# Moving the split of the first expert's weights ahead of the attention tiles, and the head norm's weights and residual from GpSimd to VectorE

**Trace summary.** One profiled execution on the slowest core, in us unless ns is written; L12 is line 12 of the kernel. 1 busy time (PEld: TensorE's weight loads), 2 busy tenths in 40 slices (PEclk: granted clock), 3 DMA queues, 4 the chain that ended last, 5 costly groups with the idle time before them and its releaser, 6 DMA issues.

```text
span 773.2 us, 14041 instructions
## 1 busy us (share of the span) xinstructions
PE 655.6 (85%) x3876; PEld 528.1 (68%) x3877; DVE 422.3 (55%) x1242; ACT 245.2 (32%) x486; POOL 286.3 (37%) x196
## 2 busy tenths in 40 slices
PE   6999979999578888630589999999999999999960
PEld 2556648888346656530478888888888888888850
DVE  3577575566456857875245554555455554555534
ACT  2443432121369443212122424223242232422214
POOL 7000010001012646768501383817565165751122
PEclk9997879999769757755799999999999999999995
DMA  8100009000400005123411115151515115111126
GB/s 290 23 0 2 0 1 218 1 1 1 170 2 2 28 0 205 70 103 132 175 52 28 27 27 190 27 190 27 190 28 186 31 27 190 28 28 29 27 27 217
DMA packets 37332, 58.01 MB, mean 75 GB/s; under 512 B 13360, under 2 KB 33456, under 8 KB 36016
## 3 DMA queue, kind: packets, MB, share of 16 engines
q1 hardware_dynamic: 24528, 43.01, 16.1%
q0 software_dynamic: 7008, 9.25, 7.1%
q10 hardware_dynamic: 5760, 5.33, 2.6%
HBM read 42.81 MB, written 14.76 MB: 74 GB/s over the span
## 4 chain that ended last, share of the span: by engine, by line
PE 69%; DVE 10%; POOL 5%; issue 5%; ACT 5%; DMA 4%; SPq 1%; POOLq 0%; DVEq 0%; ACTq 0%
PE bank L2007 25%; PE bank L2027 12%; PE bank L1662 6%; PE bank L1784 4%; PE bank L2017 4%; POOL experts_w L773 3%; PE bank L1672 2%; PE bank L1769 2%; PE bank L1772 2%; DMA region<-slots 2%; PE bank L1926 1%; PE bank L1929 1%; PE bank L1993 1%; PE bank L1887 1%; POOL small L660 1%
## 5 line engine op out<-in xcount | busy, mean ns | idle before, releaser
L2007 PE MATMUL bank<-experts_w,experts_x 128*128 x912 | 230.0, 401 | 4.0 <-POOL experts_w L773 2.3
L2007 PEld LDWEIGHTS bank<-experts_w,experts_x 128*128 128x128 f32 x912 | 166.6, 189 | 40.1 <-issue 5.2
L1594 DVE TENSOR_TENSOR region<-region,bank 128x512 f32<-128x512 f32 x76 | 52.3, 688 | 173.7 <-ACT region L1019 173.7
L784 POOL DMA_INDIRECT total<-region,rid x38 | 59.0, 1554 | 197.5 <-DVE region L1608 150.3
L2027 PE MATMUL bank<-experts_w 128*128 x912 | 127.6, 289 | 1.8 <-DVE experts_w L1598 1.1
L1019 ACT ACTIVATE region<-bank 128x512 f32<-128x512 f32 x76 | 45.4, 598 | 249.5 <-PE bank L2007 249.5
L2027 PEld LDWEIGHTS bank<-experts_w 128*128 128x128 f32 x912 | 113.7, 191 | 2.2 <-issue 2.2
L773 POOL TENSOR_TENSOR experts_w<-wstage,experts_w 128x3072 f32 x12 | 83.4, 6952 | 0.4
L660 POOL TENSOR_TENSOR small<-small 128x4 f32<-128x4 f32 (+4 forms) x18 | 25.3, 1409 | 136.0 <-DVE small L1213 101.6
L1662 PE MATMUL bank<-xcol,region 128*128 128x512 f32 x128 | 59.5, 625 | 7.2 <-DMA xcol<-in_xT 7.2
L1598 DVE TENSOR_TENSOR experts_w<-bank,experts_w 128x512 fp32r<-128x512 f32 x76 | 51.9, 683 | 1.4 <-issue 1.4
(11 more groups left out here) (318 smaller groups left out, 982.0 us busy)
## 6 DMA issues: line engine op xcount, KB each, us to landing
wstage<-in_w_exp SPq DMA_DIRECT2D x8, 3072.0 KB, 10.7
region<-slots ACTq DMA_DIRECT2D x40, 130.0 KB, 2.1
xcol<-in_xT SPq DMA_DIRECT2D x4, 512.0 KB, 7.2
xtok<-in_x SPq DMA_DIRECT2D x1, 2048.0 KB, 12.9
region<-in_ctxT SPq DMA_DIRECT2D x1, 2048.0 KB, 8.0
region<-in_ctx SPq DMA_DIRECT2D x4, 512.0 KB, 9.1
region<-total SPq DMA_DIRECT2D x4, 512.0 KB, 5.8
out<-region SPq DMA_DIRECT2D x4, 512.0 KB, 2.9
```

Source lines behind the costliest of these rows:

```text
L784: pool.indirect_dma_start(out=total, out_offset=bass.IndirectOffsetOnAxis(ap=rid[:, s:s + 1], axis=0), in_=yout[:, s], in_offset=None, com ...
L1594: dve.tensor_tensor(hmid[:, u], gsil[:, u], bank[2 * u + 1][:, :], ALU.mult).then_inc(mid_done, 1)
L2007: mm = pe.matmul(bank[2 * u + m][:, :], (xTh, xTl)[a][:, s, k, :], moving(off, w, m * KD * F + k * F + u * HALF, HALF), start=(k == 0 and ...
```

**Starting point.**

- time, median of 3 runs: 776.49 us (776.02 to 777.57)
- the profiled execution's own time: 774.68 us, span 773.2 us
- busy over the span: PE 85%, PEld 68%, DVE 55%, POOL 37%, ACT 32%
- chain that ended last: PE 69%, DVE 10%, POOL 5%, issue 5%, ACT 5%, DMA 4%
- mean granted TensorE clock: 0.893 of full speed
- load of a set of expert weights into `wstage`: 3072 KB, 10.7 us to landing

**Task.**

```python
x = _layernorm(x + scan(x))
# attention, 4 heads of 64, per batch:
h = einsum('bnst,bntd->bnsd', C / (normalizer + 1e-6), vh)
mean = h.mean(-1, keepdims=True); var = h.var(-1, keepdims=True)
hn = (h - mean) * rsqrt(var + 1e-6) * outnorm_weight   # norm over each head
x = _layernorm(x + hn)
# experts: top 2 of 8 by sparse mixer routing
logits = x @ gate_w
mult, sel = _sparse_mixer_routing(logits)
h = silu(x @ w1[e]) * (x @ w3[e])
x = _layernorm(x + sum_e(w[e] * (h @ w2[e])))
```

**Patch.** ScalarE copies five of the six high parts in the gate chain, behind the logarithm and ahead of the evacuation of the transposed maxima, and the sixth right behind that; nothing of it is left in the loop over tiles. GpSimd makes all six low parts in one row, behind its first three weighted keys and ahead of the first head norm. VectorE multiplies by the norm's weights and adds the residual for batches 0 to 2, right behind its own `head_apply`, as it did already for the last batch; GpSimd has only the powers and the scatters left there.

```diff
-            def head_weights(u):
-                pool.wait_ge(heads_done, u + 1)
-                first, n = UNITS[u]
-                rows = hbuf[:, first % NQ:first % NQ + n].rearrange("p q h d -> p q (h d)")
-                here = xtok[:, first:first + n, 0:D]
-                link(pool.tensor_tensor(rows, rows, bc(onw[:, :], 1, [P, n, D]), ALU.mult))
-                pool.tensor_tensor(here, here, rows, ALU.add).then_inc(resid_done, 1)
...
-            rsqrt(NQ * H)
-            head_weights(0)
-            rsqrt(NQ)
             pool.wait_ge(w_hi, 1)
-            low_weights(0, 2)
-            rsqrt(NQ * H)
-            head_weights(1)
-            low_weights(2, 2)
-            rsqrt(NQ)
-            low_weights(4, 2)
+            low_weights(0, WPARTS)
             pool.wait_ge(w_lo, WPARTS)
             pool.sem_inc(w_ready, 1)
+            rsqrt(NQ * H)
+            rsqrt(NQ)
+            rsqrt(NQ * H)
+            rsqrt(NQ)
             scatter(range(0, 1), 0)
             rsqrt(NQ * H)
-            head_weights(2)
             scatter(range(1, 3), 0)
...
             act.activation(lfa, lfb, ACT.Ln, bias=1.0).then_inc(gexp_done, 1)
+            def high_weights(some):
+                for n in some:
+                    part = slice(n * WPART, (n + 1) * WPART)
+                    ins = act.copy(hi_of(slot_at[0])[:, part], wstage[:, part])
+                    ins.then_inc(w_part if n < WPARTS - 1 else w_hi, 1)
+            act.wait_ge(w_loaded, 16)
+            high_weights(range(WPARTS - 1))
             wait_filled(act, "mT")
             drain("mT", act.copy(mS, ps("mT")[:, :].rearrange("p (q b n) -> p q b n", q=NQ, b=B)))
+            high_weights(range(WPARTS - 1, WPARTS))
             act.wait_ge(args_done, 1)
...
-                if SPLIT_HI <= i < SPLIT_HI + WPARTS:
-                    if i == SPLIT_HI:
-                        act.wait_ge(w_loaded, 16)
-                    part = slice((i - SPLIT_HI) * WPART, (i - SPLIT_HI + 1) * WPART)
-                    ins = act.copy(hi_of(slot_at[0])[:, part], wstage[:, part])
-                    ins.then_inc(w_part if i < SPLIT_HI + WPARTS - 1 else w_hi, 1)
...
                 if b and c == 0:
                     head_apply(b - 1)
+                    head_weights(b - 1)
```

More of the change, by code:

```diff
@@ L383, in decoder_kernel @@
         WPART = WCOLS // WPARTS
-        SPLIT_HI, SPLIT_LO = 0, 6
         ACT_PART = 2 * WCOLS // 3
```

**After the run.** The edit cost 0.86% of the run time.

| | before | after |
|---|---|---|
| time, median (lowest to highest) | 774.47 us (771.24 to 777.57), 14 runs | 781.46 us (776.31 to 788.48), 14 runs |
| ratio to before, 95% interval | | 1.0086 (1.006 to 1.0112) |
| profiled execution, span | 773.2 us | 785.7 us |
| busy DVE / POOL / PE | 422.3 / 286.3 / 655.6 us | 432.6 / 275.2 / 664.7 us |

The changed kernel is slower by 0.86%, some 7 us, and lies above the range that was given. The ratio and its interval are of fast runs alone; the run of 788.48 us was a slow one.

A forecast was written before the change was run, and what follows sets the result against it. One dependent chain of 16 attention tiles through TensorE, ScalarE and VectorE was taken as the bound, no engine full. Terms -1.0 - 1.7 - 1.7 + 2.7 gave about -1.7 us: 774.8 us, range 769.0 to 780.5.

The forecast's parts named there:

- the saving at 4.4 us: Tile chain: ScalarE's copy between tiles goes, -1.0 us, and two stretched VectorE operations shorten, -1.7 us each.
- GpSimd's low parts had a price only where they left: Low parts leave the places where they stretched small VectorE operations, -1.7 us twice; no cost given at their new place.
- a copy of 1.92 us and another small operation of 1.86 us: VectorE copies at 258.60 and 279.48 us, usually about 0.2 us; each said to hold the chain some 1.7 us.
- VectorE's two passes for batch 0: +2.7 us: No idle time for two 1.23 us passes; matmul at 251.60 us waits, transpose at 262.75 us comes 2.7 us later.
- its way to the other side: Idle of 3.1 us near 251 us drops TensorE's clock, chain work takes 5 us longer, 779.5 us; slower had 0.35.
- the passes for batches 1 and 2 were said to be free: Norm weights and residual on VectorE for batches 1 and 2: it has idle time for them, no cost in the sum.
- ScalarE's copies: -1.0 us: The 1.04 us copy at 232.41 us, between key weighting and next decay, goes; copies in the gate chain cost nothing.
- The stretched VectorE operations: -3.4 us: Copies at 258.60 and 279.48 us, stretched beside GpSimd's low parts, become short again: some 1.7 us saved on each.

**Why the prediction was wrong.**

**The outcome.** 774.8 us were forecast, 1.7 under the 776.49 us then known, in a range up to 780.5; the kernel took 781.46 us, 0.86% more than before.

**What made the kernel slower.** The change saves by splitting the weights early, and pays twice: GpSimd's row of low parts holds VectorE's products for the masked maxima, and the norm's two passes on VectorE stand ahead of sums that TensorE waits for. With the early split kept and both costs taken out, the kernel took 766.16 us, a ratio of 0.986 to the kernel before. The held products cost 0.9 to 1.0% (0.986 to 0.9956, and 0.9996 to 1.0086). The norm's passes cost 1.3 to 1.4% (0.9956 to 1.0086, and 0.986 to 0.9996). With the early split and one of the two costs the kernel is level with the one before or faster; together they make the loss. The prediction had the first cost at nothing, the second at 2.7 us where 1.3% is some 10 us, and the saving at 4.4 us where 1.4% is some 11.

**The step that failed outright: GpSimd's low parts had a price only where they left.** The prediction gave the row no price where it arrived. It arrives at 222.60 us, 0.6 us before VectorE starts the four products for the masked maxima, which the first tile waits for. Each has both inputs in SBUF, each low part is a GpSimd subtraction of two SBUF inputs, and the two engines took turns: the four took 10.98 us instead of 2.50, the scaling of the factors behind them 2.32 instead of 0.18, GpSimd's six 16.11 instead of 13.91. From GpSimd's first weighted keys to its first head power the stretch grew from 30.21 to 38.39 us. With one wait added, so that the row starts behind the first weighted scores, the products took 2.50 us, the stretch 28.92, and the kernel 774.44 us: 1.0086 became 0.9996. With the row cut into 24 smaller instructions the products took 4.50 us and the kernel 772.29 us. The Trainium skill says the same in "SBUF — State Buffer", "Who interferes with whom": a VectorE instruction with two SBUF inputs contends with a GpSimd instruction that reads SBUF, and the one that comes second is blocked for the whole of the other. By that rule, the trace agrees here: about 2.7 us per product beside parts of 2.3 us, 1.1 beside quarter parts, and no hold for the weighting with one input in PSUM (0.42 us). The sign was in the page before: a copy of 1.92 us and another small operation of 1.86 us, both beside low parts. The prediction read these as a cost that goes, and not as a price that the row takes with it to wherever it is put.

**VectorE's two passes for batch 0: +2.7 us, the wait right, the size far too small.** TensorE's new idle was 3.22 us, 3.1 had been said, and the clock stood at 0.50 (1.2 GHz) behind it: four matmuls took 1.89 us instead of 1.04. The prediction had this fall as its way to the other side, not in its sum. With both costs taken out and then the norm on VectorE put back, the stretch from the first head power to batch 0's transposes went from 15.07 to 20.75 us, +5.7; with the products held it went from 15.06 to 21.62, +6.6. The rest of the 1.3 to 1.4% isn't placed: the passes for batches 1 and 2 were said to be free, and of the two stretches up to batch 2's transposes the first grew by 4.2 us and the second by 1.5 with the row beside the products, but changed by -3.3 and +0.1 with the row behind them. Added to the kernel before, the norm on VectorE cost 0.3% (777.24 us; its interval includes none). There it also moved GpSimd's low parts, and three of the four stretched VectorE operations were short again.

**ScalarE's copies: -1.0 us, borne out.** The five pieces took 4.83 us in its idle time of the gate chain, it still waited 1.10 us for the transposed maxima, and the time from GpSimd's last power ahead of the chain to its first weighted keys was 19.0 us against 19.2. With the row behind the products, the stretch from the first weighted keys to the first head power was 28.92 and 29.27 us in two kernels against 30.21, 0.9 to 1.3 us less.

**The stretched VectorE operations: -3.4 us, direction right, too small.** The two that were named fell to 0.16 and 0.19 us. Two more of the same kind stood in the trace before and weren't counted, 2.34 us at 260.50 and 2.25 us at 291.30. With the weights split early and the norm left on GpSimd, the stretch up to batch 0's transposes took 15.06 us against 16.83, -1.8, where 1.7 had been said. The next one, up to batch 1's, took 27.32 against 35.32 us, -8.0 where -1.7 was forecast, with a granted clock of 0.81 against 0.57; with the row behind the products as well it took 30.35 us at 0.72. In that kernel with the held products, which took 771.91 us, the saving more than pays for the hold.

**What stays open.** How much of the norm's cost is the idle. With its passes one tile later the idle fell to 0.57 us and the stretch from 21.6 to 15.4 us, but the kernel took 783.36 us: in batch 2's tiles the passes then stood ahead of the routing, TensorE idled 2.81 us for it, and the clock in that stretch was 0.61. Also open is why the clock from batch 0's to batch 1's transposes came out at 0.57, 0.61, 0.68, 0.72 or 0.79 to 0.87 in kernels that differ little; each has one profile only, and its share in a stretch can't be told from chance between runs. The price of either cost is therefore taken from the times, and the 766.16 us behind both are six runs on another chip than the runs with one cost each, with an interval of 0.9 to 1.9% under the kernel before.

**What to carry to other kernels.**

Work that moves on GpSimd has two ends: price it also where it arrives, against the VectorE instructions that it will run beside, above all those with both inputs in SBUF on a chain that others wait for. If it isn't urgent, let it wait for the last of those (here one wait was worth 0.9%), or cut it small so that each hold is short (24 pieces instead of 6 gave the chain 6.5 us back). A small operation that takes ten times its usual length in a trace names such a pair; search for all of them, as here two of four were missed. Work that moves to an engine on the chain costs more than its own length when TensorE idles behind it: the passes for three batches were priced at 2.7 us, all of it for the first, and cost some 10.

**What was not expected of the hardware.**

The power on 128x16, a GpSimd instruction of 2.9 us with inputs in SBUF, held nothing: VectorE's subtraction with two SBUF inputs began inside it and took 1.22 us, as it does with GpSimd idle (the second row of L1383); it took 1.21 or 1.22 us beside that power in all eight kernels. So not every GpSimd instruction that reads SBUF holds VectorE for its length; by the rule of "SBUF — State Buffer" of the Trainium skill it would, and here the measurement decides. Timeline of the kernel after:

```profile
258.51 2.90 POOL L659 TENSOR_TENSOR small<-small 128x16 f32<-128x16 f32 x1 [19.79 <-DVE small L1203]
259.77 1.22 DVE L1383 TENSOR_TENSOR region<-region,small 128x1024 f32<-128x1024 f32 x1
...
286.02 1.22 DVE L1383 TENSOR_TENSOR region<-region,small 128x1024 f32<-128x1024 f32 x1
```

GpSimd's own loss was small: the six low parts took 2.2 us more beside the products than alone (16.11 against 13.91 us), while VectorE lost 8.5 on four products. Here the side whose instructions are short paid for the side whose instructions are long.
